# Row maxima of an attention kernel handled by half groups of queries instead of whole groups

**Profiler page.** How to read it: one execution, slowest core, us unless ns; L and a number is a source line. 1 busy time by engine, 2 the same in 40 slices (tenths; PEclk the granted TensorE clock), 3 DMA queues, 4 the chain that set the end, 5 groups by cost and what they waited for, 6 DMA issues and landing times.

```text
span 895.2 us, 20080 instructions
## 1 busy us (share of the span) xinstructions
PE 837.2 (94%) x7706; PEld 339.2 (38%) x7706; DVE 718.9 (80%) x929; ACT 682.5 (76%) x1338; POOL 182.3 (20%) x360
## 2 busy tenths in 40 slices
PE   4497999999999999999999999999999979999997
PEld 2132222222223322222232222223222579877787
DVE  5698899999999899999989999998970145544445
ACT  3286799999997899999899999988999613334432
POOL 5065000000014000001400000140036313400174
PEclk9699799999999999999999999999999999999999
DMA  5743921202222020221201011100001110122234
GB/s 155 124 116 91 254 53 25 58 5 59 56 65 58 5 59 21 44 54 58 41 5 41 23 26 43 56 6 4 6 6 52 57 33 2 59 60 57 63 104 139
DMA packets 60237, 50.22 MB, mean 56 GB/s; under 512 B 11792, under 2 KB 49776, under 8 KB 60144
## 3 DMA queue, kind: packets, MB, share of 16 engines
q1 hardware_dynamic: 58096, 44.74, 20.6%
q0 software_dynamic: 2048, 4.20, 1.6%
HBM read 29.38 MB, written 19.14 MB: 54 GB/s over the span
## 4 chain that ended last, share of the span: by engine, by line
PE 52%; DVE 27%; issue 10%; POOL 3%; ACT 3%; DMA 2%; SPq 1%; POOLq 0%; DVEq 0%
DVE neg_max L1221 24%; PE ps L969 15%; PE ps L925 14%; PE ps L1091 6%; PE ps L1114 5%; PE ps L1081 3%; PE ps L911 2%; PE ps L860 2%; PE ps L1101 2%; ACT probs L762 2%; POOL v_aug L565 1%; ACT o_rows L806 1%; PE ps L997 1%; PE ps L865 1%; POOL k_aug L680 1%
## 5 line engine op out<-in xcount | busy, mean ns | idle before, releaser
L1221 DVE TENSOR_REDUCE neg_max<-ps 128x1 f32<-128x1024 f32 x512 | 586.9, 1212 | 24.1 <-PE ps L911 23.3
L762 ACT ACTIVATE probs<-ps 128x512 f32<-128x512 f32 x1024 | 555.8, 596 | 36.3 <-PE ps L925 23.8
L969 PE MATMUL ps<-probs,v_aug 128*32 128x256 f32 x4096 | 328.3, 392 | 10.0 <-ACT o_rows L806 5.4
L911 PE MATMUL ps<-k_aug,q_aug 48*128 48x512 bf16 x1024 | 309.9, 387 | 20.8 <-DMA k_aug<-k_parts 15.0
L925 PE MATMUL ps<-q_aug,k_aug 51*128 51x512 bf16 x1024 | 313.9, 384 | 1.3 <-DVE max_parts L1243 1.0
L969 PEld LDWEIGHTS ps<-probs,v_aug 128*32 128x32 f32 x4096 | 81.2, 108 | 226.7 <-issue 123.6
L925 PEld LDWEIGHTS ps<-q_aug,k_aug 51*128 51x128 bf16 x1024 | 60.2, 94 | 205.9 <-ACT probs L762 181.7
L820 ACT ACTIVATE probs<-ps 128x352 f32<-128x352 f32 (+1 forms) x78 | 37.0, 475 | 55.8 <-PE ps L1081 43.3
L911 PEld LDWEIGHTS ps<-k_aug,q_aug 48*128 48x128 bf16 x1024 | 57.7, 94 | 44.7 <-DVE neg_max L1221 27.7
L1400 DVE TENSOR_TENSOR probs<-probs,ps 128x384 f32<-128x384 f32 x32 | 17.6, 553 | 68.6 <-ACT probs L820 39.2
L1409 DVE TENSOR_TENSOR probs<-probs,ps 128x352 f32<-128x352 f32 x46 | 24.0, 521 | 59.2 <-ACT probs L820 56.0
(11 more groups left out here) (123 smaller groups left out, 470.4 us busy)
## 6 DMA issues: line engine op xcount, KB each, us to landing
q_parts<-probs SPq DMA_DIRECT2D x24, 128.0 KB, 2.3
k_parts<-probs SPq DMA_DIRECT2D x24, 128.0 KB, 2.3
q_aug<-q_parts SPq DMA_DIRECT2D x32, 96.0 KB
k_aug<-k_parts SPq DMA_DIRECT2D x32, 96.0 KB
probs<-x_sorted SPq DMA_DIRECT2D x46, 64.0 KB, 1.9
y_sorted<-probs SPq DMA_DIRECT2D x46, 64.0 KB
w<-L_ffn_w_eDF SPq DMA_DIRECT2D x2, 1408.0 KB, 8.1
x_sorted<-zeros SPq DMA_DIRECT2D x7, 384.0 KB, 2.8
```

What stands on the lines that cost most here:

```text
L762: act.activation(probs[:, n % 2, HEAD_ORDER[p], :], ps[:, ring_bank("scores", n, p), :], ACT.Exp).then_inc(exp_done, 1)
L911: mm = pe.matmul(ps[:, tr_bank(w) + half, :], q_aug[rows, g % NG, pair, t * P:(t + 1) * P], k_aug[rows, g % NG, pair, half * CH:(half + 1) ...
L969: mm = pe.matmul(ps[32 * j:32 * j + 32, ACC, queries], v_aug[:, g % 2, t, j, :], probs[:, n % 2, j, queries], start=(t == 0 and part == 0) ...
L1221: dve.tensor_reduce(neg_max[:, w // UNITS % 2, u:u + 1], ps[:, tr_bank(w):tr_bank(w) + 2, :], mybir.AxisListType.XY, ALU.max, negate=True) ...
```

**Timings so far.**

| | before |
|---|---|
| time, median of 3 runs | 899.79 us (898.93 to 901.44) |
| profiled execution | 897.06 us, span 895.2 us |
| TensorE (PE) busy | 837.2 us, 94% |
| VectorE (DVE) busy | 718.9 us, 80%, of it row maxima (line 1221) 586.9 us, 512 of 1212 ns |
| ScalarE (ACT) busy | 682.5 us, 76%, of it exponentials (line 762) 555.8 us, 1024 of 596 ns |
| GpSimd (POOL) busy | 182.3 us, 20% |
| chain that ended last | PE 52%, DVE 27%, issue 10% |

**Reference program.**

```python
x = x + attn(layernorm(x), w_q, w_k, w_v, w_o)
#   q, k, v = 16 heads of 8;  scores = q @ k.T / sqrt(8)
#   out = softmax(scores, axis=-1) @ v;  out @ w_o.T
x = x + ffn(layernorm(x), router, w1, w3, w2, ws1, ws3, ws2)
#   top-1 of 8 experts by x @ router, gate = sigmoid(top logit)
#   silu(g*x @ w1[e]) * (g*x @ w3[e]) @ w2[e]  +  silu(x @ ws1) * (x @ ws3) @ ws2
```

**Modification.** Maxima are kept for half groups: 16 units in place of 32 are reduced before their maxima are split, turned, copied and sent, so these steps come 32 times in place of 16, each with half the columns. The order of the units follows (all 16 units of the first 512 queries, then those of the second). 26 units in place of 42 are made ahead of the first step, and the preparation of batch rows 1 to 3 goes at one stage to a unit in place of two stages to three units. A send is 4 transfers in place of 2; the send of a group's second half stands in the SyncE queue behind the group load of that step and ahead of the move of the results. Writing back and spreading the inverse denominators becomes a function of its own, called after that send. The routing of the first 24 token tiles begins 8 steps later.

```diff
...
 ALL_UNITS = GROUPS * UNITS
+HALF_UNITS = UNITS // 2
 LEAD = 5
...
 ROUTE_AT = {(c // 2 + 1) * NG * STEPS + (21, 25)[c % 2]: c for c in range(EARLY)}
-CHOOSE_AT = (ALL_UNITS - UNITS - 2 * LEAD) // 2 + 1
+CHOOSE_AT = (ALL_UNITS - HALF_UNITS - 2 * LEAD) // 2 + 1
 COUNT_AT = CHOOSE_AT + 1
...
         newton = sb("newton", [P, T], F32)
-        neg_max = sb("neg_max", [P, 2, UNITS], F32)
-        max_split = sb("max_split", [P, 2, 3, PAIRS * TB], BF16)
-        max_rest = sb("max_rest", [P, 2, PAIRS * TB], F32)
-        max_parts = sb("max_parts", [3 * UNITS, P], BF16)
+        neg_max = sb("neg_max", [P, 4, HALF_UNITS], F32)
+        max_split = sb("max_split", [P, 2 * PAIRS, 3, TB // 2], BF16)
+        max_rest = sb("max_rest", [P, 2 * PAIRS, TB // 2], F32)
+        max_parts = sb("max_parts", [3 * HALF_UNITS, P], BF16)
         ident_b = sb("ident_b", [P, P], BF16)
...
                 ring += [("scores", n + 1, p) for p in range(HG)]
-            if n % STEPS == STEPS - 4 and n // STEPS + 1 < GROUPS:
-                ring.append(("maxima", n // STEPS + 1, 0))
+            if n % TB == TB - 4 and n // TB + 1 < HALVES:
+                ring.append(("maxima", n // TB + 1, 0))
             if n in PROJECT_AT:
...
         LOADS = 2 * 6 * 16
-        MROWS = 2 * 16
+        MROWS = 2 * PAIRS * 16
...
             i, e = divmod(w % UNITS, 2)
-            pair, t = divmod(i, TB)
-            return e, pair, t
+            part, i = divmod(i, HALF_UNITS // 2)
+            pair, t = divmod(i, TB // 2)
+            return e, pair, part * TB // 2 + t
...
             e, pair, t = unit_of(w)
-            return (e * PAIRS + pair) * TB + t
-        def load_max_rows(sp, g):
+            return (e * PAIRS + pair) * (TB // 2) + t % (TB // 2)
+        def load_max_rows(sp, part):
+            g, q = divmod(part % (2 * NG), 2)
...
                 rows = slice(e * HALF + MROW, e * HALF + FULL)
-                dst = q_aug[rows, g, :, :].rearrange("c h (t q) -> c (h t) q", q=P)
-                sp.dma_start(dst, max_parts[e * 3 * PAIRS * TB:(e + 1) * 3 * PAIRS * TB, :]).then_inc(mrow_loaded[g], 16)
+                for pair in range(PAIRS):
+                    at = (e * PAIRS + pair) * 3 * TB // 2
+                    sp.dma_start(q_aug[rows, g, pair, q * CH:(q + 1) * CH],
+                                 max_parts[at:at + 3 * TB // 2, :]).then_inc(mrow_loaded[g], 16)
...
                 load_group(sp, 0, g)
-            for c in range(C0, NCH - 1):
+            for c in range(C0, NCH - 2):
                 store_chunk(c)
...
             load_max_rows(sp, 0)
-            store_chunk(NCH - 1)
+            for c in range(NCH - 2, NCH):
+                store_chunk(c)
...
                 sp.dma_start(attnT[:], o_nums[b].rearrange("q h d t -> (h d) q t")).then_inc(heads_in, 16)
+            def spread_inverses(b):
                 sp.wait_ge(rden_ready, b + 1)
...
                             gather_heads(b - 1)
+                    sp.wait_ge(max_kept, at + 2)
+                    load_max_rows(sp, at + 1)
+                    if at > 0 and g == 0:
+                        spread_inverses(b - 1)
                     move_half(at)
                     if not (last and g == NG - 1):
-                        sp.wait_ge(max_kept, b * NG + g + 2)
-                        load_max_rows(sp, (g + 1) % NG)
+                        sp.wait_ge(max_kept, at + 3)
+                        load_max_rows(sp, at + 2)
                     if b < 2:
...
             gather_heads(B - 1)
+            spread_inverses(B - 1)
...
-                whole = neg_max[:, group % 2, :].rearrange("p (e u) -> p e u", e=2)
-                pool.wait_ge(max_done, (group + 1) * UNITS)
+                whole = neg_max[:, group % 4, :].rearrange("p (u t) -> p u t", u=2 * PAIRS)
+                pool.wait_ge(max_done, (group + 1) * HALF_UNITS)
                 pool.wait_ge(maxT_psum, group)
...
                     copy_v((g + 1) // NG, (g + 1) % NG, (g + 1) % 2)
-                if s == STEPS - LEAD and g + 1 < GROUPS:
-                    split_max(g + 1)
+                if s % TB == TB - LEAD and n // TB + 1 < HALVES:
+                    split_max(n // TB + 1)
                 if n in HEADS_AT:
...
                 rows = slice(e * HALF, e * HALF + FULL)
-                if s == 0 and place == 0:
-                    pe.wait_ge(mrow_loaded[g % NG], (g // NG + 1) * MROWS)
+                if t == 0 and place == 0:
+                    pe.wait_ge(mrow_loaded[g % NG], (2 * (g // NG) + half + 1) * MROWS)
                 bank_free(pe, "scores", n, place)
...
                 pe.wait_ge(max_step, (group + 1) * 4)
-                pe.transpose(ps[0:3 * UNITS, bank, 0:P // 2].bitcast(BF16),
-                             max_split[:].rearrange("p e c u -> p (e c u)"), ident_b[:]).then_inc(maxT_psum, 1)
+                pe.transpose(ps[0:3 * HALF_UNITS, bank, 0:P // 2].bitcast(BF16),
+                             max_split[:].rearrange("p u c t -> p (u c t)"), ident_b[:]).then_inc(maxT_psum, 1)
...
             pe.wait_ge(resid_ready, 2 * C0)
-            for w in range(UNITS + 2 * LEAD):
-                if w == UNITS:
-                    max_transpose(0, tr_bank(UNITS))
+            for w in range(HALF_UNITS + 2 * LEAD):
+                if w == HALF_UNITS:
+                    max_transpose(0, tr_bank(HALF_UNITS))
                     pe.wait_ge(max_kept, 1)
...
                     score_half(0, w, half)
-                for c, stage in preparations[AHEAD + w * 2 // 3:AHEAD + (w + 1) * 2 // 3]:
+                for c, stage in preparations[AHEAD + w:AHEAD + w + 1]:
                     prepare(c, stage)
...
                             unit, half = divmod(j, 2)
-                            w = UNITS + 2 * LEAD + 2 * n + unit
+                            w = HALF_UNITS + 2 * LEAD + 2 * n + unit
                             if w >= ALL_UNITS:
...
-                    if s == STEPS - 4 and g + 1 < GROUPS:
-                        bank_free(pe, "maxima", g + 1, 0)
-                        max_transpose(g + 1, ring_bank("maxima", g + 1, 0))
+                    if s % TB == TB - 4 and n // TB + 1 < HALVES:
+                        part = n // TB + 1
+                        bank_free(pe, "maxima", part, 0)
+                        max_transpose(part, ring_bank("maxima", part, 0))
                     if n in PROJECT_AT:
...
                 u = unit_column(w)
-                dve.tensor_reduce(neg_max[:, w // UNITS % 2, u:u + 1], ps[:, tr_bank(w):tr_bank(w) + 2, :],
+                dve.tensor_reduce(neg_max[:, w // HALF_UNITS % 4, u:u + 1], ps[:, tr_bank(w):tr_bank(w) + 2, :],
                                   mybir.AxisListType.XY, ALU.max, negate=True).then_inc(max_done, 1)
...
                 group = 0
-                whole = neg_max[:, 0, :].rearrange("p (e u) -> p e u", e=2)
-                dve.wait_ge(max_done, UNITS)
+                whole = neg_max[:, 0, :].rearrange("p (u t) -> p u t", u=2 * PAIRS)
+                dve.wait_ge(max_done, HALF_UNITS)
                 dve.tensor_copy(max_split[:, :, 0, :], whole).then_inc(max_step, 1)
...
                     dve.wait_ge(*slot_free)
-                dve.tensor_copy(max_parts[:], ps[0:3 * UNITS, bank, 0:P // 2].bitcast(BF16)).then_inc(max_kept, 1)
-            for w in range(UNITS + 2 * LEAD):
-                if w == UNITS:
+                dve.tensor_copy(max_parts[:], ps[0:3 * HALF_UNITS, bank, 0:P // 2].bitcast(BF16)).then_inc(max_kept, 1)
+            for w in range(HALF_UNITS + 2 * LEAD):
+                if w == HALF_UNITS:
                     split_first_max()
-                    keep_max(0, None, tr_bank(UNITS))
+                    keep_max(0, None, tr_bank(HALF_UNITS))
                 row_max(0, w)
...
                     g, s = divmod(n, STEPS)
-                    w = UNITS + 2 * LEAD + 2 * n
-                    if s == STEPS - 3 and g + 1 < GROUPS:
-                        keep_max(g + 1, (mrow_loaded[g % NG], (g // NG + 1) * MROWS), ring_bank("maxima", g + 1, 0))
+                    w = HALF_UNITS + 2 * LEAD + 2 * n
+                    if s % TB == TB - 3 and n // TB + 1 < HALVES:
+                        keep_max(n // TB + 1, (mrow_loaded[g % NG], (2 * (g // NG) + s // TB + 1) * MROWS),
+                                 ring_bank("maxima", n // TB + 1, 0))
                     if n in INVERT_AT:
```

**Forecast.** Attention steps were taken as bound by VectorE and ScalarE at once, so only the start could win: -6.5 us for earlier attention, +3.4 for round trips, +2 for a wait, sum -1.1, giving 898.6 us, range 893 to 903.

**Effect.** Change in run time: +3.7%.

The changed kernel takes 934.95 us (median of 4 runs, 928.73 to 937.54) against 900.62 for the kernel before: a ratio of 1.0372, 95% interval 1.0337 to 1.0406. It is slower by 3.7%. The profiled execution took 934.78 us, its span is 933.0 us against 895.2, and its mean granted clock 0.944 against 0.979.

The account below looks back on a forecast made before the run.

Parts of the forecast that it names:

- sum of -1.1 us: Whole kernel: attention starting 6.5 us earlier, against 3.4 us for more round trips of maxima and 2 us of waiting.
- The pace of the steps would stay, so that only the start can win or lose.: Attention steps: VectorE and ScalarE both bind, about 17.7 to 17.9 of 18.10 us per half group, so their pace stays.
- A chunk of the preparation would take 6.7 us, bound by ScalarE, and attention would start 6.5 us earlier.: Preparation ahead of attention: 6.4 us of ScalarE per chunk, 6.7 with waits, from 7.4; attention about 6.5 us earlier.
- The second half group would wait about 2 us for its maxima behind the weights in the SyncE queue.: First group's second half: maxima needed seven steps after the start, while SyncE issues weights and group load; about 2 us lost.
- 16 more round trips of maxima would cost 3.4 us.: Attention steps: 16 more round trips, each a ScalarE gap of 0.21 us, add about 3.4 us.
- The 0.21 us that was counted: Round trip of maxima in attention: ScalarE's gap behind the copy, taken as the cost of each, 0.21 us.
- The strongest way to the other side: sends late in every batch row, and the later routing.: Sends late behind the queue in every batch row, later routing delaying the last heads: about 904 us; chance of slower 0.23.
- the tail behind them: Between last preparation chunk and attention: 16.5 us, to shrink some 3 to 4 as the first maxima's round trip moves earlier.

**Why the prediction was wrong.**

The forecast was a small gain, 898.6 us in a range of 893 to 903 (its sum of -1.1 us from 899.79 gives 898.7); measured were 934.95 us, slower by 3.7%. The main cause is TensorE's clock ahead of attention: with one stage of the preparation of batch rows 1 to 3 behind every unit (the scores of 128 queries) it stood at 0.50, half of full speed, throughout, and with the same work as two units and then two stages the kernel took 914.69 us, 20 of the 34 us less. Behind it are two waits on the sent maxima; mended one at a time they gave 6.7 us (the weights out of the queue's way) and 9.0 us (the sends one step earlier).

1. *The pace of the steps would stay, so that only the start can win or lose.* In the changed kernel the pace was not kept: half groups that nothing else disturbs took 18.9 to 19.0 us, before 18.16 and 18.36. With the three costs below taken away it nearly was: 18.35 and 18.41 us. So the units that moved from the start into the steps cost little there, and the part behind attention grew by 0.8 us in the changed kernel.

2. *A chunk of the preparation would take 6.7 us, bound by ScalarE, and attention would start 6.5 us earlier.* This is the step that failed most. It priced a chunk by ScalarE's work in a stretch where TensorE had the full clock, and put TensorE's own time at nothing; it never asked what had given that clock. With one stage of the preparation behind every unit of scores, TensorE was busy for 10.00 of 10 us from 40 to 70 us and still held at a granted clock of 0.50; its f32 products took 2.07 us in place of 1.1, a chunk 10.9 us, and attention started 13.0 us later, not 6.5 earlier. The pace by itself, put into the kernel before, kept the clock at 0.50 through the preparation and cost 3.0%, part of it by the units that then stood behind the preparation. The same work with two units and then two stages in the changed kernel had the clock at 1.00 from 50 to 60 us, a chunk of 6.2 us there and an attention 19.6 us earlier than in the changed kernel. So the order of TensorE's work was shown to be the cause. What in this order matters to the clock is not shown. Ahead of its rise in the kernel before, and with the units in pairs, two neighbouring units ran side by side in both halves of the rows: four of their matmuls took 1.04 us, as long as two alone. With every unit's scores made twice in one half of the rows the clock stayed at 0.50. But with a lead of six steps it rose between 70 and 80 us in the one-to-one order, with no two units as neighbours, so that side by side is a likely help and not a condition. The Trainium skill says in the page "TensorE: Matmul & The Clock Gate" (Part 1, "What's actually happening") that "the default state is throttled, and activity releases the throttle". The trace agrees in so far as TensorE began this stretch at 0.50, behind 15 us without work, and reached 1.00 at work in the kernel before; it differs in the changed kernel, busy for 10.00 of 10 us from 40 to 70 us and still at 0.50, and there the measurement decides. The same page of the Trainium skill ("Part 3: Packing small matmuls — row/col tiling") says that matmuls in different tiles of the array run concurrently; the 1.04 us for four against 1.03 for two agree.

3. *The second half group would wait about 2 us for its maxima behind the weights in the SyncE queue.* The wait was right in kind and too small: TensorE waited 7.1 us and came back at the half clock (0.50 from 130 to 135 us), and the stretch from the first exponential to the first copy of results took 9.0 us more. The prediction gives no working for the 2 us; it took from the kernel before that the group load begins 12.8 us after the first exponential. It began 17.5 us after it (122.89 - 105.39). The weights' transfers kept the queue until 122.8 us, the group load until 127.6, the send until 130.7. With the weights issued two at a time behind the sends the wait was 0.5 us, and the kernel took 928.26 us.

4. *16 more round trips of maxima would cost 3.4 us.* The stretch from the first to the 32nd copy of results, which holds them, grew by 15.0. The 0.21 us that was counted was read as a gap of ScalarE behind VectorE's copy; it ends at 126.44 us, ahead of the copy at 126.73, and stands behind TensorE's turn of the maxima (its matmul at 125.83). Left out was that four transfers take 2.96 us to issue where two took 1.55, so that the maxima copied two steps ahead of their scores land just too late: TensorE's scores waited for them in 19 of the 29 half groups between 140 and 700 us. With split, turn, copy and send one step earlier no scores waited on them there, and from the first to the 32nd copy of results the steps took 10.9 us less. What remained with all three costs taken away was 3.4 us, the amount forecast.

5. *The strongest way to the other side: sends late in every batch row, and the later routing.* Late sends were about 11 of the 37.8 us by which the span grew, but in most half groups, not by batch rows. The part behind the last copy, where the routing put off by 8 steps would show, grew by 0.8 us.

With two units and then two stages in turn, the weights behind the first sends and the sends one step earlier, the kernel took 894.69 us, 0.6% faster than before. Its half groups took 3.4 us longer, as forecast and by the round trips that were forecast. Its start came 6.6 us earlier, near the forecast 6.5, but this agreement is luck: some 3 us were to come from the chunks and 3 to 4 from the tail behind them. The chunks gave back nothing (38.6 us from the begin of the first to that of the sixth, before 38.4), as the round trip of the first maxima in their midst took what the others gave; the tail fell by 8.9 us (7.7 against 16.5), and the first chunk came 2.1 us later.

**What to carry to other kernels.**

When a change alters the order or the mix in which TensorE gets its work, look up the granted clock of that stretch in the trace before, and what stood next to what when it rose; durations at the full clock hold only while the clock does. Small products that use one half of the rows belong next to those that use the other half (four matmuls took 1.04 us so, and 1.88 in one half). When a transfer is cut in more and smaller ones, count the issues (here 0.7 to 0.8 us each in one queue) against the lead to the first reader, and at the start look at everything that stands in the queue ahead of it.

**What the runs showed of the hardware that was not expected.**

TensorE stayed at a granted clock of 0.50 for 60 us while the profile showed it busy for 10.00 of 10 us: in the kernel before with one stage behind every unit, from 40 to 100 us. With the scores doubled in the same half of the rows it stood at 0.50 from 40 to 120 us, busy for 9.45 of 10 us or more. In the one-to-one order with 28 units ahead of the first step the clock rose once, for one window (0.84 from 70 to 80 us), so this order makes the rise late or leaves it out, and doesn't forbid it. The fastest of the changed kernel's four runs, 928.73 us, had the highest mean clock, 0.958 against 0.942 to 0.945. In each kernel whose clock was up by then, it fell at TensorE's wait for the split of the first maxima: 3.67 us in that one, 2.93 in the kernel before (0.83 from 80 to 90 us), 3.22 with the units in pairs (0.73 from 60 to 70 us). And the issue of a send hardly grows with its size here: a transfer of 12 rows of max_parts took the SyncE queue 0.70 us (median of 128), one of 48 rows before took 0.76 (median of 32).
